# Graph layers, mixer and experts on one core: the preparation loads, orders and shares its work in another way

**Profile.** How to read it: one execution, slowest core, us unless ns; L and a number is a source line. 1 busy time by engine, 2 the same in 40 slices (tenths; PEclk the granted TensorE clock), 3 DMA queues, 4 the chain that set the end, 5 groups by cost and what they waited for, 6 DMA issues and landing times.

```text
span 5782.4 us, 74758 instructions
## 1 busy us (share of the span) xinstructions
PE 4086.9 (71%) x17795; PEld 2853.5 (49%) x17795; DVE 3472.9 (60%) x10666; ACT 2748.9 (48%) x5933; POOL 3350.9 (58%) x3492
## 2 busy tenths in 40 slices
PE   1997666766662697868777776655656565797998
PEld 1655554544542585556655555534444444333665
DVE  4367766666677536867888887755555555722111
ACT  0455766666661233578888887522222222243222
POOL 0113777777765744377777777377777777211222
PEclk9998777787785698978988998878777877898999
DMA  3194555555542344244544445344444444210110
GB/s 99 59 261 123 145 139 141 139 139 139 139 111 70 113 123 119 80 132 131 133 132 132 132 132 137 95 132 129 128 129 129 128 128 129 71 43 27 37 32 27
DMA packets 347488, 660.26 MB, mean 114 GB/s; under 512 B 78834, under 2 KB 196608, under 8 KB 346664
## 3 DMA queue, kind: packets, MB, share of 16 engines
q0 software_dynamic: 156336, 433.90, 28.0%
q1 hardware_dynamic: 190732, 221.57, 13.2%
HBM read 541.11 MB, written 115.45 MB: 114 GB/s over the span
## 4 chain that ended last, share of the span: by engine, by line
PE 24%; issue 14%; DVE 12%; POOL 12%; DMA 4%; ACT 3%; DVEq 1%; POOLq 0%; SPq 0%; ACTq 0%
POOL AR L992 8%; PE ps L1216 6%; PE ps L2592 3%; PE ps L2573 3%; DMA AR<-D_z,SRCI 3%; PE ps L2281 3%; PE ps L2069 2%; POOL AR L1670 2%; DVE AR L1106 2%; PE ps L2293 1%; POOL D_sx L1660 1%; DVE AR L1079 1%; DVE AR L1084 1%; PE ps L1178 1%; PE ps L2058 1%
## 5 line engine op out<-in xcount | busy, mean ns | idle before, releaser
L992 POOL DMA_INDIRECT AR<-D_z,SRCI x1856 | 1800.2, 970 | 675.5 <-issue 502.1
L1216 PE MATMUL ps<-AR 128*128 128x264 f32 (+2 forms) x5568 | 1784.1, 475 | 209.9 <-DVE AR L1079 72.4
L1216 PEld LDWEIGHTS ps<-AR 128*128 128x128 f32 x5568 | 1254.3, 236 | 525.0 <-issue 152.7
L992 POOL DMA_INDIRECT AR<-D_h,SRCI x904 | 871.8, 964 | 277.3 <-issue 244.6
L1106 DVE TENSOR_TENSOR AR<-ps,AR 128x264 f32 (+2 forms) x1392 | 588.1, 423 | 163.6 <-DVE AR L1106 128.8
L1263 ACT ACTIVATE AR<-iota_n,NREL 128x128 f32<-128x128 f32 x1856 | 587.2, 389 | 13.2 <-PE ps L1216 10.2
L1084 DVE TENSOR_TENSOR AR<-AR,ps 128x1024 f32<-128x1024 f32 x464 | 558.3, 1203 | 0.0
L1186 PE MATMUL ps<-ident,AR 128*128 128x128 f32 (+2 forms) x174 | 60.2, 346 | 648.5 <-DVE AR L1027 648.5
L1025 DVE TENSOR_TENSOR AR<-AR 128x128 f32<-128x128 f32 (+2 forms) x174 | 49.1, 282 | 781.6 <-SPq L969 779.8
L1280 ACT ACTIVATE AR<-ps 128x128 f32<-128x128 f32 (+2 forms) x174 | 46.5, 267 | 832.4 <-PE ps L1186 827.3
L1276 ACT ACTIVATE AR<-AR,ones 128x1024 bf16<-128x1024 bf16 x348 | 399.5, 1148 | 11.3
(11 more groups left out here) (442 smaller groups left out, 7755.0 us busy)
## 6 DMA issues: line engine op xcount, KB each, us to landing
AR<-D_rel SPq DMA_DIRECT2D x348, 256.0 KB
D_sx<-AR SPq DMA_DIRECT2D x8, 6370.0 KB
AR<-D_z,SRCI POOLq DMA_INDIRECT x1856
AR<-D_h,SRCI POOLq DMA_INDIRECT x928
D_y<-AR SPq DMA_DIRECT2D x106, 128.0 KB, 1.7
AR<-in_L_ffn_Wd SPq DMA_DIRECT2D x8, 1024.0 KB, 12.0
AR<-D_mask SPq DMA_DIRECT2D x58, 128.0 KB
D_h<-AR SPq DMA_DIRECT2D x49, 132.0 KB, 1.7
```

Of the source, the lines that this page charges most:

```text
L992: e.indirect_dma_start(out=GV[:, u % 48, :], out_offset=None, in_=D_row[L.i], in_offset=bass.IndirectOffsetOnAxis(ap=SRCI[:, u:u + 1], axi ...
L1216: t = e.matmul(banks[n % 3][:, 0:YW], Sr[:, u % 8, :], GV[:, u % 48, L.GW - YW:L.GW], start=(i == 0), stop=(i == 1))
```

**Old kernel.**

- median of three runs: 5789.2 us (5780.65 to 5792.94)
- profiled execution: 5784.15 us, span 5782.4 us
- busy share of the span: PE 71%, DVE 60%, POOL 58%, ACT 48%
- mean granted TensorE clock: 0.847
- chain that ended last: PE 24%, issue 14%, DVE 12%, POOL 12%, DMA 4%, ACT 3%
- first matmul of the stage behind the preparation: starts at 125.23 us

**Computes.**

```python
edge_index = jnp.stack([src, dst])
xn = _layernorm(x, axis=-1)
x = x + _L0_gnn_ref(xn, edge_index, L0_gnn_W, ...) + _L0_mix_ref(xn[None], L0_mix_Wqkv, ...)[0]
x = x + _L0_ffn_ref(_layernorm(x, axis=-1)[None], ...)[0]
xn = _layernorm(x, axis=-1)
x = x + _L1_gnn_ref(xn, ..., src, dst) + _L1_mix_ref(xn[None], ...)[0]
x = x + _L1_ffn_ref(_layernorm(x, axis=-1)[None], ...)[0]
...
def _layernorm(x, axis=-1, eps=1e-05):
    m = jnp.mean(x, axis=axis, keepdims=True)
    v = jnp.var(x, axis=axis, keepdims=True)
    return (x - m) / jnp.sqrt(v + eps)
...
# _L0_gnn_ref; the attentions of layer 1 are alike
h = jnp.einsum('nf,fhd->nhd', x, W)
a_src = jnp.sum(h * att_src, axis=-1)
a_dst = jnp.sum(h * att_dst, axis=-1)
e = jax.nn.leaky_relu(a_src[src] + a_dst[dst], NEG_SLOPE)
e_max = jax.ops.segment_max(e, dst, num_segments=N)
e_exp = jnp.exp(e - e_max[dst])
denom = jax.ops.segment_sum(e_exp, dst, num_segments=N)
alpha = e_exp / (denom[dst] + 1e-16)
out = jax.ops.segment_sum(h[src] * alpha[:, :, None], dst, num_segments=N)
```

**Modification.** SyncE no longer loads x. ScalarE issues it, in three pieces and the tail, and behind it the weights that SyncE loaded after the first meeting. The statistics are taken in four parts that stand at other places in VectorE's order. The block table comes back after the keys, and WORDS are made after the masks. ScalarE makes relb and NREL, which VectorE made; the transposes of the two tables go to two banks. Semaphores that are early used for one thing count on for a later one (left out below, where they are only waited for at a higher count).

```diff
@@ -187,7 +187,8 @@
             e.wait_ge(all_there, 5 * n)
 
 
-        edges_in, x_in, x_tail_clear, consts = early_sem("edges_in"), early_sem("x_in"), early_sem("x_tail_clear"), early_sem("consts")
+        edges_in, x_tail_clear, consts = early_sem("edges_in"), early_sem("x_tail_clear"), early_sem("consts")
+        x_in = [early_sem(n) for n in ("x_in", "x_then_blank_out", "x_then_join_in")]
         guards_out, last_in, pow_in, slots_ready = early_sem("guards_out"), early_sem("last_in"), early_sem("pow_in"), early_sem("slots_ready")
         blocks_out, blocks_in, rows_out = early_sem("blocks_out"), early_sem("blocks_in"), early_sem("rows_out")
         keys_out, keys_in, mask_ready = early_sem("keys_out"), early_sem("keys_in"), early_sem("mask_ready")
...
@@ -232,9 +233,6 @@
         def prep_sync(e):
             e.dma_start(se_flat[0:E].rearrange("(a b) -> a b", a=10), A["src"].rearrange("(a b) -> a b", a=10)).then_inc(edges_in, 16)
             e.dma_start(de_flat[0:E].rearrange("(a b) -> a b", a=10), A["dst"].rearrange("(a b) -> a b", a=10)).then_inc(edges_in, 16)
-            e.dma_start(X[:, 0:48, :], A["x"][0:6144, :].rearrange("(b p) f -> p b f", p=128)).then_inc(x_in, 16)
-            e.wait_ge(x_tail_clear, 1)
-            e.dma_start(X[0:LAST, 48, :], A["x"][6144:N, :]).then_inc(x_in, 16)
             e.wait_ge(consts, N_CONSTS)
             e.dma_start(se_flat[E:NT * 256].unsqueeze(0), padi[0:1, 0, :]).then_inc(edges_in, 16)
             e.dma_start(de_flat[E:NT * 256].unsqueeze(0), padi[0:1, 1, :]).then_inc(edges_in, 16)
...
@@ -245,8 +243,6 @@
             e.dma_start(gi[0:1, :], D_de[:, 255:256].rearrange("t a -> a t")).then_inc(last_in, 16)
             e.wait_ge(slots_ready, 1)
             e.dma_start(D_b.rearrange("j p -> p j"), bsi[:, :]).then_inc(blocks_out, 16)
-            e.wait_ge(blocks_out, 16)
-            e.dma_start(bi[0:1, 1:NSP + 1], D_b.rearrange("j p -> (j p)").unsqueeze(0)).then_inc(blocks_in, 16)
             for j in range(4):
                 e.wait_ge(key_ready, j + 1)
                 e.dma_start(D_key[1 + j * 32768:1 + (j + 1) * 32768, :].rearrange("(s e) a -> s (e a)", e=256), key[:, j, :]).then_inc(keys_out, 16)
...
@@ -256,6 +252,8 @@
             e.wait_ge(keys_out, 64)
             for j in range(4):
                 e.dma_start(kw[:, j, :], bass.AP(D_key.tensor, D_key.offset + j * 32768, [[256, 128], [1, 258]])).then_inc(keys_in, 16)
+            e.wait_ge(blocks_out, 16)
+            e.dma_start(bi[0:1, 1:NSP + 1], D_b.rearrange("j p -> (j p)").unsqueeze(0)).then_inc(blocks_in, 16)
             e.wait_ge(mask_ready, 1)
             for j in range(4):
                 e.dma_start(D_mask[256 * j:256 * j + 256].rearrange("(s v) t e -> s (v t e)", v=2), masks[:, 2 * j:2 * j + 2, :, :].rearrange("p v t l -> p (v t l)")).then_inc(rows_out, 16)
...
@@ -300,6 +298,7 @@
             for h in range(4):
                 e.memset(hmask[32 * h:32 * h + 32, 32 * h:32 * h + 32], 1.0)
                 e.memset(hmask[32 * h:32 * h + 32, 128 + h:129 + h], 1.0)
+            stats(e, 0, 16)
             e.wait_ge(last_in, 16)
             e.wait_ge(consts, N_CONSTS)
             e.tensor_scalar(gi[0:1, :], gi[0:1, :], 7, None, ALU.logical_shift_right).then_inc(*dv.up())
...
@@ -321,17 +320,7 @@
             e.tensor_copy(tsi[:, :], tsf[:, :])
             e.tensor_scalar(b128[:, :], bsf[:, :], 128.0, None, ALU.mult)
             e.tensor_copy(bsi[:, :], bsf[:, :]).then_inc(slots_ready, 1)
-            e.wait_ge(blocks_in, 16)
-            e.tensor_copy(bf[0:1, 1:NSP + 1], bi[0:1, 1:NSP + 1]).then_inc(*dv.up())
-            e.wait_ge(*dv.now())
-            e.wait_ge(pow_in, 16)
-            e.tensor_tensor(dl[0:1, :], bf[0:1, 1:NW * 24 + 1], bf[0:1, 0:NW * 24], ALU.subtract).then_inc(*dv.up())
-            e.wait_ge(*dv.now())
-            e.tensor_tensor(dl[0:1, :], dl[0:1, :], pw[0:1, :], ALU.mult).then_inc(*dv.up())
-            e.wait_ge(*dv.now())
-            e.tensor_reduce(wf[0:1, :], dl[0:1, :].rearrange("p (w i) -> p w i", i=24), AX.X, ALU.add).then_inc(*dv.up())
-            e.wait_ge(*dv.now())
-            e.tensor_copy(WORDS[0:1, :], wf[0:1, :])
+            stats(e, 16, 24)
             for j in range(4):
                 e.wait_ge(dst_in, 16 * (j + 1))
                 e.tensor_copy(df[:, j, :], di[:, j, :]).then_inc(*dv.up())
...
@@ -348,11 +337,10 @@
                 e.scalar_tensor_tensor(out=key[:, j, :], in0=df[:, j, :], scalar=1.0, in1=vm[:, j, :], op0=ALU.add, op1=ALU.mult).then_inc(*dv.up())
                 e.wait_ge(*dv.now())
                 e.tensor_scalar(key[:, j, :], key[:, j, :], -1.0, None, ALU.add).then_inc(key_ready, 1)
-                e.tensor_copy(relb[:, j, :], rel[:, j, :]).then_inc(low_ready, 1)
                 e.wait_ge(cols_tr, j + 1)
                 u = slice(256 * j, 256 * j + 256)
-                e.tensor_copy(NREL[:, u].rearrange("p (s v) -> p v s", v=2), banks[2][:, 0:256].rearrange("p (v s) -> p v s", v=2))
-                e.tensor_copy(SRCI[:, u].rearrange("p (s v) -> p v s", v=2), banks[2][:, 256:512].rearrange("p (v s) -> p v s", v=2)).then_inc(cols_copied, 1)
+                e.tensor_copy(SRCI[:, u].rearrange("p (s v) -> p v s", v=2), banks[3][:, 0:256].rearrange("p (v s) -> p v s", v=2)).then_inc(cols_copied, 1)
+            stats(e, 24, 36)
             e.wait_ge(keys_in, 64)
             before, here, behind = kw[:, :, 0:256], kw[:, :, 1:257], kw[:, :, 2:258]
             SA, SB = same[:, 0:1024], same[:, 1024:2048]
...
@@ -376,13 +364,24 @@
             e.tensor_tensor(flags[:, 3, :], flags[:, 0, :], masks[:, :, 2, 127], ALU.min)
             e.tensor_tensor(flags[:, 4, :], flags[:, 1, :], masks[:, :, 2, 127], ALU.min)
             e.tensor_scalar(flags[:, 2, :], flags[:, 0, :], -1.0, -BIG, ALU.mult, ALU.add).then_inc(mask_ready, 1)
-            e.wait_ge(x_in, 32)
-            e.wait_ge(x_tail_clear, 1)
-            stats(e)
+            e.wait_ge(blocks_in, 16)
+            e.tensor_copy(bf[0:1, 1:NSP + 1], bi[0:1, 1:NSP + 1]).then_inc(*dv.up())
+            e.wait_ge(*dv.now())
+            e.wait_ge(pow_in, 16)
+            e.tensor_tensor(dl[0:1, :], bf[0:1, 1:NW * 24 + 1], bf[0:1, 0:NW * 24], ALU.subtract).then_inc(*dv.up())
+            e.wait_ge(*dv.now())
+            e.tensor_tensor(dl[0:1, :], dl[0:1, :], pw[0:1, :], ALU.mult).then_inc(*dv.up())
+            e.wait_ge(*dv.now())
+            e.tensor_reduce(wf[0:1, :], dl[0:1, :].rearrange("p (w i) -> p w i", i=24), AX.X, ALU.add).then_inc(*dv.up())
+            e.wait_ge(*dv.now())
+            e.tensor_copy(WORDS[0:1, :], wf[0:1, :])
+            stats(e, 36, NB)
             meet(e, 1)
 
-        def stats(e):
-            for b in range(NB):
+        def stats(e, b0, b1_):
+            for b in range(b0, b1_):
+                if b % 16 == 0 and b < 48:
+                    e.wait_ge(x_in[b // 16], 32 if b == 32 else 16)
                 e.bn_stats(BN[:, b % 8, :], X[:, b, :]).then_inc(*dv.up())
                 e.wait_ge(*dv.now())
                 e.bn_aggr(MV[:, b, :], BN[:, b % 8, :]).then_inc(*dv.up())
...
@@ -394,14 +393,24 @@
             for j in range(4):
                 e.wait_ge(cols_ready, j + 1)
                 if j:
-                    e.wait_ge(cols_copied, j)
+                    e.wait_ge(cols_copied, 2 * j)
                 for v in range(2):
                     e.transpose(banks[2][:, 128 * v:128 * v + 128], nrel[:, j, 128 * v:128 * v + 128], ident[:, :])
-                    t = e.transpose(banks[2][:, 256 + 128 * v:384 + 128 * v], sf[:, j, 128 * v:128 * v + 128], ident[:, :])
+                    t = e.transpose(banks[3][:, 128 * v:128 * v + 128], sf[:, j, 128 * v:128 * v + 128], ident[:, :])
                 t.then_inc(cols_tr, 1)
             meet(e, 1)
 
         def prep_scalar(e):
+            for i in range(3):
+                e.dma_start(X[:, 16 * i:16 * i + 16, :], A["x"][2048 * i:2048 * i + 2048, :].rearrange("(b p) f -> p b f", p=128)).then_inc(x_in[i], 16)
+            e.wait_ge(x_tail_clear, 1)
+            e.dma_start(X[0:LAST, 48, :], A["x"][6144:N, :]).then_inc(x_in[2], 16)
+            weights_in(e)
+            for j in range(4):
+                e.wait_ge(cols_ready, j + 1)
+                e.activation(relb[:, j, :], rel[:, j, :], ACT.Copy).then_inc(low_ready, 1)
+                e.wait_ge(cols_tr, j + 1)
+                e.activation(NREL[:, 256 * j:256 * j + 256].rearrange("p (s v) -> p v s", v=2), banks[2][:, 0:256].rearrange("p (v s) -> p v s", v=2), ACT.Copy).then_inc(cols_copied, 1)
             meet(e, 1)
 
 
...
@@ -523,27 +532,30 @@
         mark0 = AR.at
         att_tmp0, att_wb0 = AR.take(256), AR.take(2, 256)
         r_x0, r_o0 = AR.ring(3, 256), AR.ring(4, 272)
-        mix0_in = early_sem("mix0_in")
-
-        def mix0a_sync(e):
-            feature_sync(e, LAYERS[0], WA0, "gW0", mix0_in)
+        mix0_in, wa0_in = early_sem("mix0_in"), early_sem("wa0_then_experts_in")
+
+        def weights_in(e):
```

(20 more changed lines are left out.)

**Predicted.** In the preparation, the first 125 us, a chain of VectorE, SyncE's transfers and GpSimd's gathers sets the time. Meeting 26.5 us earlier plus 8.7 us weights wait gone, sum 35: 5789.2 - 35 = 5754 us, 8 in 10 between 5742 and 5769.

**Effect.** Faster: a run takes 0.55% less time than it did.

The changed kernel takes 5753.5 us (median of five, 5750.3 to 5769.2) against 5788.2 us for the kernel before, timed beside it: a ratio of 0.9945, 95% interval 0.9931 to 0.9959. By the medians it is 34.7 us faster, and the interval of the ratio, which goes by the means, is some 24 to 40 us; the prediction was 5754 us.

A forecast was written before the change was run, and what follows sets the result against it.

The forecast's parts named there:

- The last nodes, 10 us less: Early in the preparation, VectorE gets to the last nodes at about 20.5 us instead of 30.5: 10 us less.
- That 16 blocks hold the chain: In the preparation, 16 blocks of statistics (8.5 us), possible once x's first third lands near 12 us, hold VectorE until about 20.5.
- Gathered rows before the block table, 4.5 us less: In the preparation, VectorE takes gathered rows as they land, not after the block table: about 4.5 us less.
- ScalarE's two copies add little: In the preparation's passes, two copies moved to ScalarE add little to the saving, since the gathers pace these passes.
- The 12 blocks ahead of the masks, 1 us too long: In the preparation, 12 blocks of statistics placed ahead of the masks may outlast their wait by 1 us.
- The meeting at 83.5 us, set by SyncE: Behind masks ending near 71 us, SyncE needs 12.5 us of stores, so all engines meet near 83.5 us, 26.5 us less.
- The weights, 8.7 us: Behind the first meeting, VectorE's wait of 8.7 us for the first weights disappears.
- The clock: Later stages: TensorE's granted clock, 0.847 on average, some 3% less after the shorter rest; 5795 us; chance of slower 0.02.

**Why the prediction was right.**

The kernel became 34.7 us faster (5788.2 to 5753.5 us), and 35 was forecast. The cause is the preparation ahead of the first dense stage: the first normed block starts at 89.84 us instead of 124.68, 34.8 us earlier. By its stations the masks end 13.2 us earlier, the first meeting of all engines follows them after 13.0 us instead of 25.9, and the first normed block follows the meeting after 5.8 us instead of 14.5: 13.2, 12.9 and 8.7 us less, where the forecast had 13.2, 13.5 and 8.7. That the whole time hits it to 0.3 us is luck, since the interval of the gain is some 24 to 40 us. Three moves make it. Statistics that stood behind the masks went into waits of VectorE: with all of them put back behind, the block starts 15.7 us later. x went out of SyncE's queue: with x alone put back, 11.7 us later. The first weights are loaded early: with them alone put back behind the meeting, 8.1 us later. Each of these is read from one profiled execution; the whole times of the three (5769.4, 5768.4 and 5763.3 us) lie the same way, but their intervals overlap with the changed kernel's.

- **The last nodes, 10 us less: right, and for the reason given.** The step was: edges, pads and last nodes no longer stand behind x in SyncE's queue, the last nodes are there before 18 us, and 16 blocks of statistics hold VectorE until 20.5. (Of the edges this was misread: they were issued ahead of x, at 0.74 and 1.75 us.) VectorE takes them at 20.77 us instead of 30.52. Without these blocks they were seen to land at 17.73, and with x back on SyncE's queue at 32.11, when the masks ended 10.8 us later. The Trainium skill, "DMA: Bandwidth & Descriptors", section "Issuing engines are not separate DMA queues", says that issuing from two engines saves only the issuing time, as all transfers run on the same engines and interleave. The trace agrees as to what is saved, and here that time was long: in the kernel before, the issue of x's last piece held SyncE for 15.9 us, so the pads were issued at 18.98 us and now at 3.0. The load of the last nodes, which waits for them, is issued 17.6 us earlier (9.85 instead of 27.40), and 16.0 us of this is the pads' earlier issue. The section "Queues, rings and completion order" of the same page says that a DMA engine takes turns between the queues' rings. The trace agrees in that, with all statistics put back behind the masks, the last nodes landed at 17.7 us while ScalarE was still issuing x until 20.1; it does not show the turns themselves.
- **That 16 blocks hold the chain: only for this one step.** With all statistics put back behind the masks the last nodes are taken 3 us earlier, at 17.73, and it brings nothing at the end: the gathers then start at 27.43 instead of 30.46, but their first rows come at 39.37 instead of 40.35, and the masks end at 71.17 instead of 71.05. I had expected the masks 8 us earlier there, and was wrong. Beside x the last nodes took 7.9 us from issue to use, and beside the weights the first gather took 11.9 us, where with the weights put back behind the meeting it took 8.7; the last 1.0 us of the lead went in the passes, where VectorE waited 2.4 us for later rows against 1.2.
- **Gathered rows before the block table, 4.5 us less: 3.8.** From the slots' end to the first row it was 14.8 us (39.16 to 53.96) and is 11.0 us (29.39 to 40.35). With the table ahead of the rows again, in a single run, the masks ended 5.6 us later, since its store and load took until 44.9 us.
- **ScalarE's two copies add little: right.** The four passes, from first rows to last key, take 13.1 us after and 12.8 before, though VectorE has two copies less in each; it waits for rows instead. With the copies back on VectorE it was 13.5 us, in a single run, and 11.2 us with the block table ahead of the rows again, where VectorE waits for none of them.
- **The 12 blocks ahead of the masks, 1 us too long: no.** They end at 60.4 us, and with them put back behind the masks the keys came at 60.57. The masks end at 71.05 us; 71 was forecast.
- **The meeting at 83.5 us, set by SyncE: right.** It falls at 84.06 us, 13.0 us behind the masks, where 12.5 were counted; VectorE was done 3.5 us before. This is why 36 blocks (19 us) put back cost 15.7 us.
- **The weights, 8.7 us: right.** The wait for them behind the meeting is gone, and with the weights put back it is 8.9 us.
- **The clock: no effect.** The risk named was some 3% less of TensorE's granted clock after a shorter rest. It was 0.849 after and 0.847 before. With 38.5 us of repeated statistics put in at the end of the preparation, so that the first normed block started at 124.42 us again, the kernel took 1.0001 times the time before (0.9992 to 1.0011) at a clock of 0.850.

The parts are not independent. Alone they cost 15.7, 11.7 and 8.1 us, which happens to be near the 34.8 in sum, but the block table and words put back ahead cost 7.0 us more in a single run. The words cost nothing where they now stand because VectorE is no longer last at the meeting; in the kernel before, where it was last, what it did outside its waits counted in full (this is read from the order of the kernel; no run moves the words alone in it). What the profiled executions differ by at a step (the first rows between 38.8 and 41.3 us with nothing altered ahead of them but the load of weights, SyncE's stores behind the masks between 12.7 and 14.4 us) leaves some 2 us in each of these numbers open.

**What to carry to other kernels.**

In a stage that one chain of small transfers sets, look at what stands ahead of each of them in its queue, and give the large loads that nobody needs yet to another queue. Work that does not depend on the chain belongs into its waits, as far as another engine will not be last at the next meeting anyway; count what that engine needs there before counting the whole work as saved. To see where a saving sits, put idle work of the same length back at the end of the stage: if the old time returns, the rest of the kernel had no part in it.

**What the runs showed of the hardware.**

- Issuing a large load can hold the engine that issues it: SyncE 15.9 us at the last piece of x in the kernel before, ScalarE 7.7 us at the same piece in the changed kernel. What stands behind it in the program is issued that much later.
- A small load takes longer beside a large one: the last nodes took 3.1 us from issue to use after x was done (27.40 to 30.52 in the kernel before), 4.2 us beside the first weights (27.89 to 32.11, with x on SyncE's queue), and 7.9 us beside x (9.79 to 17.73).
- The first gather, from its start to the use of its rows, took 8.7 us with no weights in flight (30.14 to 38.81) and 8.8 us with x and the weights done (41.81 to 50.62, with x on SyncE's queue); beside the weights 9.2 to 11.9 us, the most where it began earliest, at 27.43; 9.2 to 10.9 us of it with the same order of work ahead, so some 1.7 us is scatter. So a lead ahead of such a gather is partly given back, 2.0 of 3.0 us here.
